# Four more groups of unread constant products in TensorE's stream over the first two batches

## The diff under test

`warm` is told where to write, and four calls are added in TensorE's stream: 5 products behind `products()`, 7 ahead of `m_part(1, 0, 0)` (into the last 128 columns of `kl`), 9 behind `turn_q(1, 0)` and 5 ahead of `turn_k(1, 0, 1)`. Each product is 128x128 by 128x128. The calls that were there keep their place, number and target.

```diff
-                def warm(n):
+                def warm(n, spare):
+
 
                     pe.wait_ge(ones_set, 1)
                     for _ in range(n):
-                        pe.matmul(ob[:, 0:P], ones_p[:], ones_p[:], start=True, stop=True)
+                        pe.matmul(spare, ones_p[:], ones_p[:], start=True, stop=True)
...
-                    warm(5); k_log(0, 0); warm(6); k_log(1, 0); turn_k(0, 0, 0); spread_scale(1)
-                    turn_k(0, 1, 0); warm(3); turn_k(1, 0, 0); k_log(2, 0); spread_scale(2); turn_k(1, 1, 0)
-                    products(); spread_scale(3); k_log(3, 0); turn_k(2, 0, 0); m_part(0, 0, 0)
+                    warm(5, ob[:, 0:P]); k_log(0, 0); warm(6, ob[:, 0:P]); k_log(1, 0); turn_k(0, 0, 0); spread_scale(1)
+                    turn_k(0, 1, 0); warm(3, ob[:, 0:P]); turn_k(1, 0, 0); k_log(2, 0); spread_scale(2); turn_k(1, 1, 0)
+                    products(); warm(5, ob[:, 0:P]); spread_scale(3); k_log(3, 0); turn_k(2, 0, 0); m_part(0, 0, 0)
...
-                    m_part(1, 0, 0); q_log(3, 0); m_part(1, 1, 0); m_part(1, 2, 0); q_log(4, 0)
+                    warm(7, kl[:, N - P:N]); m_part(1, 0, 0); q_log(3, 0); m_part(1, 1, 0); m_part(1, 2, 0); q_log(4, 0)
...
-                    turn_q(1, 0); turn_k(0, 0, 1); spread_scale(6); q_log(6, 0); turn_k(0, 1, 1); k_log(1, 1)
-                    q_log(7, 0); turn_q(2, 0); turn_q(3, 0); turn_k(1, 0, 1); k_log(2, 1); turn_k(1, 1, 1)
+                    turn_q(1, 0); warm(9, ob[:, 0:P]); turn_k(0, 0, 1); spread_scale(6); q_log(6, 0); turn_k(0, 1, 1); k_log(1, 1)
+                    q_log(7, 0); turn_q(2, 0); turn_q(3, 0); warm(5, ob[:, 0:P]); turn_k(1, 0, 1); k_log(2, 1); turn_k(1, 1, 1)
```

More of the change, by code:

```diff
@@ L545, in iteration @@
                 if isinstance(t, int) and t == -1:
-                    warm(11); spread_scale(0)
+                    warm(11, ob[:, 0:P]); spread_scale(0)
                 elif isinstance(t, int) and t == 0:
-                    warm(5); k_log(0, 0); warm(6); k_log(1, 0); turn_k(0, 0, 0); spread_scale(1)
-                    turn_k(0, 1, 0); warm(3); turn_k(1, 0, 0); k_log(2, 0); spread_scale(2); turn_k(1, 1, 0)
-                    products(); spread_scale(3); k_log(3, 0); turn_k(2, 0, 0); m_part(0, 0, 0)
+                    warm(5, ob[:, 0:P]); k_log(0, 0); warm(6, ob[:, 0:P]); k_log(1, 0); turn_k(0, 0, 0); spread_scale(1)
+                    turn_k(0, 1, 0); warm(3, ob[:, 0:P]); turn_k(1, 0, 0); k_log(2, 0); spread_scale(2); turn_k(1, 1, 0)
+                    products(); warm(5, ob[:, 0:P]); spread_scale(3); k_log(3, 0); turn_k(2, 0, 0); m_part(0, 0, 0)
                     m_part(0, 1, 0); turn_k(2, 1, 0); q_log(0, 0); m_part(0, 2, 0); m_part(0, 3, 0)
                     q_log(1, 0); q_log(2, 0); turn_k(3, 0, 0); spread_scale(4); turn_k(3, 1, 0)
-                    m_part(1, 0, 0); q_log(3, 0); m_part(1, 1, 0); m_part(1, 2, 0); q_log(4, 0)
+                    warm(7, kl[:, N - P:N]); m_part(1, 0, 0); q_log(3, 0); m_part(1, 1, 0); m_part(1, 2, 0); q_log(4, 0)
                     m_part(1, 3, 0); q_log(5, 0); a_part(0); turn_q(0, 0); spread_scale(5); k_log(0, 1)
-                    turn_q(1, 0); turn_k(0, 0, 1); spread_scale(6); q_log(6, 0); turn_k(0, 1, 1); k_log(1, 1)
-                    q_log(7, 0); turn_q(2, 0); turn_q(3, 0); turn_k(1, 0, 1); k_log(2, 1); turn_k(1, 1, 1)
+                    turn_q(1, 0); warm(9, ob[:, 0:P]); turn_k(0, 0, 1); spread_scale(6); q_log(6, 0); turn_k(0, 1, 1); k_log(1, 1)
+                    q_log(7, 0); turn_q(2, 0); turn_q(3, 0); warm(5, ob[:, 0:P]); turn_k(1, 0, 1); k_log(2, 1); turn_k(1, 1, 1)
                     spread_scale(7); q_log(0, 1); turn_q(4, 0); m_part(0, 0, 1); m_part(0, 1, 1); k_log(3, 1)
```

## The program it belongs to

```python
x = x + xattn(layernorm(x), ctx, ctx, Wq, Wk, Wv, Wo, bo, g)   # x, ctx: (32, 128, 1024)
x = x + einsum('bsi,oi->bso', layernorm(x), dequantize(weight_q4, weight_scale)) + bias

def xattn(q, k, v, ...):          # 8 heads of 64, over 1024 positions
    qh = softmax(Wq q, over the 64 of a head) * 64 ** -0.5
    kh = softmax(Wk k, over the positions)
    out = Wo (per head: (kh vh^T)^T qh) + bo
    return out / max(norm(out, over channels), 1e-12) * g * sqrt(128)
```

## Baseline

| | before |
|---|---|
| time, median of 3 runs | 1450.94 us (1446.54 to 1453.04) |
| profiled execution: its own time, its span | 1451.0 us, 1449.3 us |
| busy: PE, DVE, ACT, POOL | 98%, 85%, 65%, 57% of the span |
| chain that ended last | PE 92%, DMA 2%, DVE 2%, ACT 1%, POOL 1%, issue 1% |
| granted clock from 24 to 28, 36 to 40, 60 to 64, 64 to 68 us | 0.62, 0.82, 0.69, 1.00 |
| VectorE busy from 52 to 56 and 64 to 68 us | 4.00 and 3.99 us of 4 |

### One profiled run, no edit

How to read it: one execution, slowest core, us unless ns; L and a number is a source line. 1 busy time by engine, 2 the same in 40 slices (tenths; PEclk the granted TensorE clock), 3 DMA queues, 4 the chain that set the end, 5 groups by cost and what they waited for, 6 DMA issues and landing times.

```text
span 1449.3 us, 27210 instructions
## 1 busy us (share of the span) xinstructions
PE 1426.4 (98%) x8554; PEld 1183.7 (82%) x8554; DVE 1236.4 (85%) x2161; ACT 938.5 (65%) x1597; POOL 823.4 (57%) x790
## 2 busy tenths in 40 slices
PE   8889999999999999999999999999999999999998
PEld 6677888888888888888888888888888888888876
DVE  7898889988889988889888889888889888889872
ACT  5576666666666666666666666666666666666652
POOL 4566555555655555655555655555655555656561
PEclk9899999999999999999999999999999999999999
DMA  4121222232222232222232222232222232222112
GB/s 144 49 89 59 88 88 73 72 102 87 87 87 73 72 102 87 87 87 73 72 102 87 87 87 73 72 102 87 87 87 73 73 102 87 87 87 73 59 59 88
DMA packets 72978, 120.92 MB, mean 83 GB/s; under 512 B 13148, under 2 KB 47064, under 8 KB 72952
## 3 DMA queue, kind: packets, MB, share of 16 engines
q1 hardware_dynamic: 72952, 120.59, 25.5%
HBM read 103.54 MB, written 17.03 MB: 83 GB/s over the span
## 4 chain that ended last, share of the span: by engine, by line
PE 92%; DMA 2%; DVE 2%; ACT 1%; POOL 1%; issue 1%; SPq 0%; DVEq 0%; POOLq 0%; ACTq 0%
PE tb L391 17%; PE ob L237 8%; PE yb L237 8%; PE ob L239 8%; PE ob L238 8%; PE yb L239 8%; PE yb L238 8%; PE kl L237 4%; PE kl L238 4%; PE kl L239 4%; PE ql L237 4%; PE ql L239 4%; PE ql L238 4%; PE kl L459 2%; PE kl L465 1%
## 5 line engine op out<-in xcount | busy, mean ns | idle before, releaser
L1077 POOL TENSOR_TENSOR qs<-qs,q_rz 128x512 f32<-128x512 f32 x256 | 268.2, 1048 | 408.0 <-DVE q_rz L835 407.7
L841 DVE TENSOR_TENSOR qT_lo<-tb,qT_hi 128x512 fp32r<-128x512 f32 x256 | 173.1, 676 | 63.9 <-ACT qT_hi L623 63.6
L629 ACT ACTIVATE qs<-qs 128x512 f32<-128x512 f32 x256 | 163.1, 638 | 90.3 <-DVE qs L823 90.2
L237 PE MATMUL yb<-wT_hi,xT_hi 128*128 128x512 f32 x504 | 217.6, 432 | 1.0 <-DVE xT_lo L932 0.6
L637 ACT ACTIVATE ek<-kl,k_nmax 128x1024 f32<-128x1024 f32 x128 | 143.0, 1117 | 113.3 <-DVE k_nmax L847 111.2
L645 ACT CAST kT_hi<-tb 128x512 fp32r<-128x512 f32 x256 | 145.3, 584 | 89.5 <-PE tb L391 86.4
L239 PE MATMUL yb<-wT_hi,xT_lo 128*128 128x512 f32 x504 | 198.9, 395 | 0.0
L238 PE MATMUL yb<-wT_lo,xT_hi 128*128 128x512 f32 x504 | 198.5, 394 | 0.0
L853 DVE TENSOR_TENSOR kT_lo<-tb,kT_hi 128x512 fp32r<-128x512 f32 x256 | 168.2, 677 | 34.3 <-ACT kT_hi L645 34.1
L623 ACT CAST qT_hi<-tb 128x512 fp32r<-128x512 f32 x256 | 147.3, 588 | 72.7 <-PE tb L391 72.3
L823 DVE TENSOR_TENSOR qs<-ql,q_max 128x512 f32<-128x512 f32 x256 | 172.3, 674 | 4.5 <-PE tb L391 3.5
(11 more groups left out here) (123 smaller groups left out, 3453.6 us busy)
## 6 DMA issues: line engine op xcount, KB each, us to landing
cx<-in_ctx_dram SPq DMA_DIRECT2D x32, 512.0 KB, 3.3
xa<-in_x_dram SPq DMA_DIRECT2D x32, 512.0 KB, 4.0
cx<-in_ctx_t_dram SPq DMA_DIRECT2D x32, 512.0 KB, 3.7
x1b<-in_f_bias_dram SPq DMA_DIRECT2D x32, 512.0 KB, 3.9
xr<-in_x_dram SPq DMA_DIRECT2D x32, 512.0 KB, 3.3
nrm<-rn_rows SPq DMA_DIRECT2D x31, 512.0 KB, 3.6
out_dram<-x1b SPq DMA_DIRECT2D x31, 512.0 KB, 2.9
xr<-in_q_t_dram SPq DMA_DIRECT2D x4, 256.0 KB, 4.9
```

Source lines behind the costliest of these rows:

```text
L237: pe.matmul(dst, w_hi, m_hi, start=start, stop=False)
L629: nc.scalar.activation(qs[:, i % 4, :], qs[:, i % 4, :], ACT.Exp).then_inc(q_exp, 1)
L841: nc.vector.tensor_tensor(qT_lo[at], bank_of(t, "qT", i, d)[:].rearrange("p (j n) -> p j n", j=JC), qT_hi[at], ALU.subtract).then_inc(take ...
L1077: nc.gpsimd.tensor_tensor(v, v, q_rz[:, i % 4, :].unsqueeze(2).to_broadcast([P, HEADS, DH]), ALU.mult).then_inc(q_scaled, 1)
```

## Forecast, written ahead of the run

The prediction took TensorE, busy for 98% of the span, to bound the kernel. Half of the 8.7 us of lost clock, about 4.4 us, off 1450.9 us gave 1446.5 us, between 1442 and 1452 us.

## Measured

Change in run time: -0.3%.

With the four groups the kernel takes 1446.06 us (median of 18 runs, 1444.06 to 1449.90) against 1450.36 us before (18 runs, 1446.54 to 1455.26). The ratio is 0.997, with a 95% interval of 0.9959 to 0.9981: 4.3 us, or 0.3%, faster. The profiled execution took 1446.33 us.

What follows compares the result with a forecast made beforehand.

Steps and rivals of the forecast that it cites:

- The breaks are filled and nothing is put on the path: 26 products at 0.25 us each all but fill four TensorE waits, adding next to nothing to the path.
- The way to a slower kernel: Waits move, products block ready work, the clock still falls: 26 products cost 6.5 us, 1457 us; chance 0.06 (slower by over 0.5%).
- Up to 8.7 us come back: TensorE matmuls running at half speed in the first 65 us give back up to 8.7 us if the clock holds.
- Half of it reaches the end: About 4.4 of 8.7 us shortens the kernel, as an early TensorE waits longer for VectorE, busy at 52-56 and 64-68 us.
- Each fall stands behind its break: In the first 65 us, two half-speed stretches follow waits of 1.83 and 2.60 us, a smaller dip one of 1.21 us.

## Review

### Why the prediction was right, and where its steps were not

The main cause of the outcome is that TensorE's clock is held at full speed while the kernel starts up: the mean granted clock went from 0.994 to 0.999 in the profiled executions (8.7 to 1.4 us lost), and the time from 1450.36 to 1446.06 us. Between the end of `products()` and the `a_part` of batch 1 the same matmuls took 58.7 us of TensorE before and 52.7 us after, the 6.6 us of the products not counted. That it is the clock, and not just something standing in these places, is seen with products of 1 column instead of 128, which hold TensorE nearly as long: the clock was 0.998 or more in only 1 of 12 runs (16 of 18 with whole ones), and the median 1449.81 us. And time goes with the clock in single runs: the kernel without the products takes 1446.2 to 1447.3 us in the three runs that happened to have a clock of 0.999, the kernel with them 1449.9 us in the two runs that fell to 0.996. This last tie is not pure, as first loads that land late move clock and time together: in one execution, of the kernel with the third group alone, TensorE waited 3.25 us for them instead of 1.22, ahead of any group, and the clock behind that wait was 0.73 from 16 to 20 us.

The forecast of 1446.5 us, within 1442 to 1452, held, and in part by luck: less clock came back than it allowed for, and more of it reached the end.

*The breaks are filled and nothing is put on the path.* Right. It sized a product at 0.25 us from the group of six that stood there already; the new groups took 1.38, 1.73, 2.17 and 1.28 us, and behind the last three TensorE still waited 0.26, 0.51 and 1.38 us; the first held up the step behind it by less than 0.1 us. The way to a slower kernel (the 26 products held up ready work, for 6.5 us) did not come about.

*Up to 8.7 us come back.* 7.3 us did; a fall is left. Some 0.5 of the 8.7 us could not: the clock was at 0.61 in the last 1.3 us, when TensorE had no more work. The prediction tied a small fall to the break of 1.21 us behind `products()`. Filling it kept the clock from 24 to 28 us, but the next matmuls finished sooner, the wait for VectorE behind them grew from 0.9 to 2.17 us, and the clock stood at 0.68 from 28 to 32 us instead. With that group alone the kernel took 1452.76 us against 1451.59 us, no difference that the runs resolve (0.9990 to 1.0021). With only that group left out it took 1447.26 us against 1449.15 us, a ratio whose interval (0.9974 to 1.0001) overlaps the whole change's 0.9959 to 0.9981: what the first group is worth stays open.

*Half of it reaches the end.* 4.3 of 7.3 us did (4.7 between the two profiled executions). The reason given, that a faster TensorE waits longer for VectorE and ScalarE, is seen between the first `a_part` and that of the next batch: 3.5 us of clock came back, the breaks grew by about 1.6 us, and the stage is 1.80 us shorter. The half itself was a guess, and a low one for the whole kernel. By a straight line through the runs of the kernel before, on either chip, 0.001 of mean clock, 1.45 us of lost clock, goes with 1.0 or 1.3 us of time; but late loads can be in that line too, so it is no clean price of the clock.

*Each fall stands behind its break.* This step failed, though the sum did not suffer. The prediction said that the clock was low only in the first 65 us, behind three breaks, and took those falls as fixed: fill the breaks, and they are gone. That was one execution. With only the 7 products ahead of `m_part(1, 0, 0)`, only the 9 behind `turn_q(1, 0)` or only the 5 behind `products()`, the kernel took 1451.49, 1452.28 and 1452.76 us against 1451.59 us, no gain that the runs resolve, and the mean clock over the runs stayed at 0.9944, 0.9944 and 0.9946 (0.9942 before); separate cures would have added up to the 0.999 of the whole change. In the profiles of these kernels the clock held behind a filled break and fell at another, while an unfilled break of 1.83 us, behind which it had stood at 0.50, had full clock behind it twice. A further break of 1.65 to 1.88 us near 100 us, which no group fills, had half clock behind it in five of the eight profiles, but not in those of the kernel before and of the whole change. The 7 and the 9 products together, which sit ahead of the two long falls that the prediction read, kept the clock at 0.998 or more in 7 of 12 runs; with the 5 ahead of `turn_k(1, 0, 1)` added it was 10 of 12, with all four groups 16 of 18, and with none 8 of 58. The break of those last 5, with no fall behind it in the profile before, had one (0.68 from 60 to 64 us) in the profile with only the 7 and the 9. Why filling the early breaks also keeps the clock at the later, open one in most runs is not shown.

The Trainium skill, on the page "TensorE: Matmul & The Clock Gate", section "What's actually happening", says that the throttled state is the default and activity releases it, and lists two states, the half and the full rate, 1.2 and 2.4 GHz. The traces agree: 0.50 in the whole stretch from 40 to 44 us, 1.00 once the break ahead of it is filled. The same section says that the chip's look at the activity runs freely and is not reset when a kernel starts, so that the point of change varies. The runs fit that, though none shows the reason: the same program had mean clocks from 0.991 to 0.999.

### What to carry to other kernels

Where TensorE's waits at start-up let its clock fall, products that nobody reads, sized to end before the wait does, can give the clock back; but fill several neighbouring breaks together, since one filled alone did not raise the mean clock here, while three or four together kept it at 0.998 or more in most runs. Read a fall of the clock from many runs (the mean grant beside each time), not from one profile: its place there is one draw. Before two profiles are compared, see whether their first loads landed alike. And expect less than the lost clock back, as part of it turns into longer waits for the engines beside it.

### What was not expected of the hardware

- A wait of 1.83 us ahead of the same matmul had a clock of 0.50 behind it in the kernel before and 1.00 in the kernel with only the first group. One of 1.65 us near 100 us had full clock behind it in the kernel before and half clock in four others. Breaks of this length let the clock fall only some of the time.
- First loads that land late reach far: a transfer that VectorE waited 2.73 us for left the kernel 3.1 us behind by 27 us, the wait and the fall of the clock behind it together.
- The kernel before ranges from 1446.22 to 1458.40 us over 35 runs on one chip, with mean clocks from 0.999 to 0.991. The kernel after ranges over 5.8 us, 1444.06 to 1449.90.
- Five fp32 products that stream 1 column take 1.28 us, against 1.38 us with 128 columns: at this size the time is hardly that of the columns, but nearly that of their ten weight loads, 1.19 us in both.
